# Turning the next expert tile's rows before the second layer, and copying the edge attributes' tail in sixteen pieces

## The edit

In `graph_passes` the two transfers of the attributes at block 18 become one transfer of 784 rows at each of the blocks 18 to 33 (the last one in two, of 432 and 352 rows). In `experts` TensorE turns the rows of tile t+1 before it multiplies tile t-2 by the second layer, and VectorE copies the turned rows before it adds the second bias.

```diff
--- before.py
+++ after.py
@@ -695,6 +695,17 @@
             for state in c.state0:
                 sp.dma_start(state[EP:EP + 1, :], st[0:1, 1, G - 1, :]).then_inc(dumped, 16)
             others = 0
+
+            def copy_attributes(a):
+                over_engines = lambda rows: rows.rearrange("(a n) w -> a (n w)", a=16)
+                ea, lo = A["edge_attr_256"], (112 + a) * T
+                real = min(T, E - lo)
+                sp.dma_start(over_engines(c.ea_tail[a * T:a * T + real, :]), over_engines(ea[lo:lo + real, :])).then_inc(other, 16)
+                if real == T:
+                    return 1
+                sp.dma_start(over_engines(c.ea_tail[a * T + real:(a + 1) * T, :]), over_engines(ea[0:T - real, :])).then_inc(other, 16)
+                return 2
+
             for blk in range(NB):
                 u = blk % U
                 d, n = way(blk)
@@ -705,12 +716,8 @@
                     sp.wait_ge(bd, 1)
                     for q in range(2):
                         sp.dma_start(c.ends[1][q].rearrange("(p l) -> p l", l=LO), ends[:, q, :]).then_inc(ends_out, 16)
-                    ea = A["edge_attr_256"]
-                    sp.dma_start(c.ea_tail[0:E - 112 * T, :].rearrange("(a n) w -> a (n w)", a=16),
-                                 ea[112 * T:E, :].rearrange("(a n) w -> a (n w)", a=16)).then_inc(other, 16)
-                    sp.dma_start(c.ea_tail[E - 112 * T:16 * T, :].rearrange("(a n) w -> a (n w)", a=16),
-                                 ea[0:EP - E, :].rearrange("(a n) w -> a (n w)", a=16)).then_inc(other, 16)
-                    others += 2
+                if 0 <= blk - FIRST < 16:
+                    others += copy_attributes(blk - FIRST)
                 if blk == FIRST + 2:
                     sp.wait_ge(ends_out, 32)
                     sp.dma_start(startn[:], c.ends[1][0][0:NI * P].rearrange("(p i) -> p i", i=NI)).then_inc(starts_in, 16)
@@ -1871,14 +1878,14 @@
                     if t >= 2:
                         v.wait_ge(htd, t - 1)
                     tt(hid[:, t % 2, :], psH[t % 2][:, :], b1[:, bass.ds(expert[t] * HID, HID)], ALU.add).then_inc(hb, 1)
+                if t + 1 < NT:
+                    turned_rows(t + 1)
                 if t >= 2:
                     y = t - 2
                     v.wait_ge(yd, y + 1)
                     if y >= R3:
                         v.wait_ge(st[y % R3], 16 * (y // R3))
                     tt(rows_out[:, y % R3, :], psY[y % 2][:, 0:D], b2[:, bass.ds(expert[y] * D, D)], ALU.add).then_inc(yb, 1)
-                if t + 1 < NT:
-                    turned_rows(t + 1)
                 if t < NI - first_col[1]:
                     place(first_col[1] + t)
                 for n in range(len(PARTS) - 1):
@@ -1971,6 +1978,8 @@
                     for k in range(HC):
                         last = turn(psHT[(t - 1) % 2][:, k * P:(k + 1) * P], hid[:, (t - 1) % 2, k * P:(k + 1) * P], c.ident[:])
                     last.then_inc(htd, 1)
+                if t + 1 < NT:
+                    turn_rows(t + 1)
                 if t >= 2:
                     y = t - 2
                     pe.wait_ge(htc, y + 1)
@@ -1980,8 +1989,6 @@
                         last = mm(psY[y % 2][:, 0:D], hT[:, y % 2, k, :], w2[:, bass.ds(expert[y] * (HC * D) + k * D, D)],
                                   start=(k == 0), stop=(k == HC - 1))
                     last.then_inc(yd, 1)
-                if t + 1 < NT:
-                    turn_rows(t + 1)
 
 
 def layer1_tables(c):
```

## The program it belongs to

```python
def _L0_ffn_ref(x, Wg, bg, W1, b1, W2, b2):   # D = 256, 8 experts, 512 hidden, top 2
    gate_scores = x @ Wg + bg
    _, idx = jax.lax.top_k(gate_scores, K)
    mask = jax.nn.one_hot(idx, E, dtype=x.dtype).sum(axis=-2)
    h = jax.nn.gelu(jnp.einsum('td,edh->teh', xf, W1) + b1[None], approximate=False)
    y = jnp.einsum('teh,ehd->ted', h, W2) + b2[None]
    out = jnp.einsum('ted,te->td', y, mf)

x = x + _L0_gnn_ref(_layernorm(x), edge_index, ...)     # two attention passes over the edges
x = x + _L0_ffn_ref(_layernorm(x)[None], ...)[0]        # the experts
x = x + _L1_gnn_ref(_layernorm(x), edge_index, edge_attr_256, ...)
x = x + _L1_ffn_ref(_layernorm(x)[None], ...)[0]
```

## Where the time went without the edit

| | us |
|---|---|
| median of 3 runs (lowest, highest) | 5898.32 (5891.51, 5899.26) |
| the profiled execution | 5889.27 |
| its span | 5887.5 |
| TensorE matmul busy | 2894.1 (49%) |
| VectorE busy | 3811.9 (65%) |
| ScalarE busy | 1441.5 (24%) |
| GpSimd busy | 3381.2 (57%) |

### Its profile

How to read it: one execution, slowest core, us unless ns; L and a number is a source line. 1 busy time by engine, 2 the same in 40 slices (tenths; PEclk the granted TensorE clock), 3 DMA queues, 4 the chain that set the end, 5 groups by cost and what they waited for, 6 DMA issues and landing times. The chain is left out here.

```text
span 5887.5 us, 49851 instructions
## 1 busy us (share of the span) xinstructions
PE 2894.1 (49%) x13052; PEld 2231.5 (38%) x13052; DVE 3811.9 (65%) x6117; ACT 1441.5 (24%) x2526; POOL 3381.2 (57%) x3382
## 2 busy tenths in 40 slices
PE   7513200000000000036888858588888888885777
PEld 5412200000000000035555523477777777774456
DVE  7357778885555545456332345599999999995763
ACT  1123323331333333211222211122222222221320
POOL 0267767777777777572320246677777777773200
PEclk9655555555555555565999979799999999996888
DMA  3033353332353333233321224799999999994113
GB/s 97 35 94 106 106 175 106 107 108 78 108 214 107 107 112 111 85 100 113 102 86 55 85 95 176 243 324 324 324 324 323 324 324 324 324 324 134 64 50 138
DMA packets 289926, 961.77 MB, mean 163 GB/s; under 512 B 79009, under 2 KB 119592, under 8 KB 248229
## 3 DMA queue, kind: packets, MB, share of 16 engines
q0 software_dynamic: 171296, 483.60, 27.2%
q1 hardware_dynamic: 118484, 476.59, 24.3%
HBM read 626.03 MB, written 345.69 MB: 165 GB/s over the span
## 5 line engine op out<-in xcount | busy, mean ns | idle before, releaser
L1235 PE MATMUL e_psE<-e_we,e_eaT 128*128 128x256 f32 x3136 | 900.0, 413 | 266.1 <-DVE e_wv L1134 142.3
L1097 POOL DMA_INDIRECT e_kv<-kv,rec x784 | 875.4, 1117 | 267.4 <-issue 238.5
L765 POOL DMA_INDIRECT g_g<-t,rec x784 | 775.0, 989 | 278.4 <-issue 278.1
L765 POOL DMA_INDIRECT g_g<-t,dst_of x784 | 743.3, 948 | 259.3 <-issue 257.5
L1235 PEld LDWEIGHTS e_psE<-e_we,e_eaT 128*128 128x128 f32 x3136 | 646.8, 209 | 387.0 <-ACT e_eaT L1178 286.3
L1393 PE MATMUL j_psM<-ident,tail 128*128 128x128 f32 x32 | 7.5, 429 | 1150.0 <-PEq L53 1150.0
L1236 PE MATMUL e_psE<-e_kv,ident 128*128 128x256 f32 x1568 | 507.9, 408 | 0.0
L802 DVE TENSOR_TENSOR_SCAN g_wv<-g_fx,g_wv 128x2176 f32<-128x2176 f32 x98 | 459.0, 4683 | 0.4 <-issue 0.4
L1393 PEld LDWEIGHTS j_psM<-ident,tail 128*128 128x128 f32 x32 | 7.0, 330 | 1150.8 <-issue 1150.8
L1104 POOL DMA_INDIRECT e_q<-q,q_of x392 | 370.6, 945 | 119.4 <-issue 119.4
L942 ACT ACTIVATE g_st<-g_wv 128x2048 f32<-128x2048 f32 x98 | 375.9, 3836 | 0.0
(11 more groups left out here) (513 smaller groups left out, 6546.1 us busy)
## 6 DMA issues: line engine op xcount, KB each, us to landing
state<-e_st SPq DMA_DIRECT2D x98, 1088.0 KB
e_ea<-in_edge_attr SPq DMA_DIRECT2D x98, 896.0 KB, 9.4
state_f<-g_st SPq DMA_DIRECT2D x49, 1088.0 KB, 4.3
state_b<-g_st SPq DMA_DIRECT2D x49, 1088.0 KB, 4.2
m_work<-xs SPq DMA_DIRECT2D x119, 128.0 KB, 2.2
ys<-m_work SPq DMA_DIRECT2D x119, 128.0 KB, 1.7
xs<-g_ta SPq DMA_DIRECT2D x28, 512.0 KB
g_g<-t,rec POOLq DMA_INDIRECT x784
```

What stands on the lines that cost most here:

```text
L765: pool.indirect_dma_start(g[:, u, j, :], None, tab, bass.IndirectOffsetOnAxis(ap=at_, axis=0)).then_inc(gat[u], 16)
L1097: pool.indirect_dma_start(kv[:, u, b, :], None, c.kv, bass.IndirectOffsetOnAxis(ap=c.rec[:, t, 1:2], axis=0)).then_inc(gkv[u][b // 4], 16)
L1235: nc.tensor.matmul(half, eaT[:, m, j, k, :], we[:, k, :], start=(k == 0), stop=False)
```

## Measured

Faster: a run takes 2.6% less time than it did.

The kernel went from 5896.45 us (median of 4 runs) to 5740.21 us (5733.34 to 5744.07, 4 runs), a ratio of 0.9736 with a 95% interval of 0.9721 to 0.975: 156 us less, where 117 us were forecast.

The account below looks back on a forecast made before the run. TensorE was taken to set the expert tiles' pace, and GpSimd to issue the graph passes' gathers without pause except one stop. The two gains add: 5898 - 94 - 23 = 5781 us, range 5765 to 5815.

Parts of the forecast that it names:

- The mechanism in the expert stage: Expert tiles: turning and copying rows ahead of the second layer removes TensorE's 0.82 us wait a tile, 94 us counted.
- the prediction's way to the other side: Expert number's load (0.47 us) fills TensorE's gap, each piece delays its block 2 us: 5902 us; chance of slower 0.02.
- The attributes' term: Graph passes, block 18: copying in sixteen pieces removes GpSimd's one 27.7 us stop in issuing gathers; 23 us counted.
- The range: Forecast time of the whole kernel: 5765 to 5815 us around 5781 us.

## Afterwards

### Why the prediction was right in its direction and too small

The main cause of the 156 us is that TensorE no longer stops once in each of the 119 expert tiles. With the tiles' new order alone the kernel took 5764.55 us against 5891.88 us, 127 us less; with the attributes' sixteen pieces alone it took 5868.94 us against 5893.62 us, 25 us less.

**The mechanism in the expert stage held.** The prediction said that TensorE stands still for 0.82 us a tile because VectorE's copy of the next tile's turned rows comes last, and that the copy would be done a microsecond before it is wanted if both engines' orders are changed. It ended at 3006.16 us for a group that started at 3007.22 us, and the stage's recorded wait went from 99.4 to 3.2 us. Both moves are needed. With TensorE's alone, VectorE's copy still stood behind the second bias and so behind the whole second layer; the wait grew to 1.04 us, a tile took 5.41 us and the kernel 5912.49 us, 21 us more. With VectorE's alone, the wait shrank to 0.60 us, a tile took 4.97 us and the kernel 5860.9 us, 31 us less.

**The size of that term was wrong.** The prediction took the recorded wait as the whole gain: "TensorE's groups close up to about 4.37 us a tile", that is the interval from one tile to the next less the wait, and counted 94 us. They closed up to 4.10 us, and the stage became 124.4 us shorter, of which 96.2 us are recorded waits and 28.2 us are not.

The missing 0.27 us a tile are lost around a stop, outside the recorded wait. Three lines show where, the first two from the kernel before, the third from the kernel after (PEld is TensorE's loading of weights):

```profile
3083.00 0.30 PEld L1964 LDWEIGHTS m_psH<-m_w,m_work 128*128 128x128 f32 x2 [1.06 <-issue]
3084.82 0.60 PE L1972 MATMUL m_psHT<-ident,m_work 128*128 128x128 f32 x4
3007.01 0.41 PEld L1971 LDWEIGHTS m_psH<-m_w,m_work 128*128 128x128 f32 x2
```

- Ahead of the stop, 0.16 us. The recorded durations of matmul groups overlap when the groups follow each other: the turning of the rows lasts 0.38 us but the next group starts 0.22 us behind its start (3005.27 to 3005.49), and the second layer lasts 1.89 us but the first layer starts 1.73 us behind its start (3005.49 to 3007.22). Before, the wait was counted from the recorded end of the last matmul, so this overlap was lost ahead of it. The profile models the ends of matmuls, so the split between "wait" and "overlap" is the profile's; the distances between starts do not depend on it.
- Behind the stop, 0.09 us. The first layer took 1.81 us from its start to that of the next group (3083.01 to 3084.82), where it takes 1.72 us without a stop (3003.12 to 3004.84). The rows that are waited for are loaded as the weights of this group: behind the stop their load starts with the first matmul (3083.00 and 3083.01), without a stop 0.21 us ahead of it (3007.01 and 3007.22). That this is the reason of the 0.09 us is my reading, which no run tested.

Together that is 0.25 us of the 0.27. The test was to give the new order one stop a tile back, by making VectorE's copy four times: the wait was 0.42 us, half of that before, and the interval less the wait was 4.36 us again, not 4.10. It was 4.36 or 4.37 us in all four kernels that stop once a tile, with waits of 0.42, 0.60, 0.82 and 1.04 us, so the cost belongs to the stop and not to its length. The stops went in 116 of the 119 tiles; at 0.26 us each that is 30 us, where the stage has 28.2 us.

In the Trainium skill, "TensorE: Matmul & The Clock Gate", the section "Step-by-step: what each phase is for" says that the drain of one matmul overlaps the fill of the next, so that the gap between matmuls that follow each other does not contain it. The trace is in line with it: a group's successor starts 0.16 us before the group's recorded end. As the ends are modelled, this is no measurement of the drain itself.

The granted clock is no part of it. Away from the first 100 us of the stage (0.98 before, 0.95 after) it was 1.00, which is the level of 2.4 GHz, both before, with TensorE busy for 84% of the time, and after, with 100%; a stretch of 100 us of each kernel (after each engine's busy time, the third column from the end is the clock):

```profile
2984.00:3084.00 100.00, 83.89 (x345) 55.04 (x346) 38.37 (x86) 21.17 (x38) 20.46 (x22) 1.00 0.27 82
2963.00:3063.00 100.00, 100.00 (x442) 70.38 (x441) 41.08 (x89) 26.77 (x48) 7.58 (x8) 1.00 0.25 77
```

Nor did the expert number's load fill the gap, as the prediction's way to the other side had it: the stage keeps 3.2 us of waits in all.

**The attributes' term was right.** The prediction counted 23 us, because one stop of GpSimd of 27.7 us, beside the copy in one burst, should go. With the pieces alone the longest idle time between two gathers fell from 27.7 to 5.2 us and their idle time in all by 24.9 us; the tile stage began 18.7 us sooner in the trace, and the kernel became 25 us shorter (17 to 37). That each piece would cost its block 2 us, 32 us in all, did not come true. Nor is any cost of the pieces seen in the gathers: those of the first direction were busy for 779.4 us with the pieces, and for 775.0 to 781.1 us in the five kernels with the burst. One figure on the way was misread: the prediction let a piece move 1.6 MB, in and out, at 329 GB/s, in 5 us. That rate counts each byte once (in the window of 740 to 830 us the queue of this copy has 16.3 MB, of which the copy is 12.8 and three stores are 3.3), so a piece is 0.8 MB and by the same estimate takes 2.4 us. The sum did not use it. The prediction's "some 15 us" by which a buffer of gathers comes free ahead of its use is 12 to 15 us in the blocks ahead of the burst.

**The range was too narrow** on the side of the faster. Both recorded waits taken whole, 99.4 and 27.7 us, give 5771 us, and the range reached down to 5765. The 28 us that the tile stage gave beside its wait had no place in it.

### What to carry to other kernels

When a change takes a stop of TensorE away altogether, price it by distances between starts: the interval now, less the distances between starts that its groups show where they already follow each other. The recorded wait is only a part, here 0.82 of 1.09 us. Shortening a stop gave back only the wait (0.22 us of wait and 0.21 us of the tile when it went from 0.82 to 0.60 us); removing it gave 0.27 us more. When a loop hands rows from one engine to another, reorder both queues or look at which of the two still holds the chain: TensorE's move alone made this kernel 21 us slower, VectorE's alone gave 31 us, and the two together 127. A large copy that nobody waits for can be cut up and spread over a loop of gathers, where what it costs is read from the idle time of the engine that issues them and from when the next stage begins. No run here tells apart what the cutting gave and what the spreading gave.

### What the runs showed of the hardware that was not expected

A stop of TensorE at the granted clock of 1.00 cost 0.26 to 0.27 us more than the trace records as its wait in these tiles, whatever its length between 0.42 and 1.04 us.

The load of the expert's number on TensorE's queue is not at the place where the program has it. In the kernel before, its trace records are:

```profile
L1959 PEldq TENSOR_LOAD <-m_table x1: 299/299/299, 3084.1 to 3084.1; - x1
L1959 PEldq FUSED_REGOPS  x1: 151/151/151, 3084.5 to 3084.5; - x1
```

(PEldq is a queue of TensorE.) The program has this load behind the turning of the rows and ahead of the first layer, whose matmuls take their addresses from it. The turning is recorded at 3081.80 us and next at 3086.99 us, the first layer at 3083.01 and next at 3088.19. The load at 3084.1 us is too late for the first of the two tiles, so it is that of the second, and it ran some 4 us ahead of its matmuls, beside those of the tile before. I read this as the sequencer being ahead of the matmuls, which no run tested; what the runs show is that the load cost nothing that can be seen, with 3.2 us of waits left in 119 tiles.

One copy of 12.8 MB from DRAM to DRAM, started beside small gathers, held them up altogether: for 24.5 us VectorE waited for a gather, GpSimd issued none for 27.7 us, and the DMA engines moved 329 GB/s from 760 to 780 us and 266 GB/s in the 20 us behind. The longest time that a store of a block's state took to land was 25.2 us, where 4.2 is the median. The same bytes in sixteen pieces left no idle time between gathers above 5.2 us, 5.4 in the kernel with both parts, and no such store took longer than 10.6 us.
